# A fused attention and mixture-of-experts kernel: its end in halves, its head reordered, its routing tail in three steps, two products on GpSimd

## The chip, the cores and the metric

One core of a Trainium2 chip runs the whole kernel. The metric is the device time of one execution in microseconds. The core has five engines that run side by side and meet at semaphores: TensorE (PE; PEld is its weight load), VectorE (DVE), ScalarE (ACT), GpSimd (POOL) and SyncE (SP), which here issues most of the DMAs. Each engine works through its own instructions strictly in the order in which the kernel wrote them, so a wait holds up everything behind it on that engine.

## The reference

The input x has 2048 tokens of 128 numbers. It is normalised once; the attention and the experts read the same xn.

```python
xn = layernorm(x)
# attention: 16 heads of 8, causal, T5 relative bias
q, k, v = (xn @ W.T + b for W, b in ((Wq, bq), (Wk, bk), (Wv, bv)))
sim = q @ k.T + rel_emb[bucket(i - j)] * SCALE      # -inf where j > i
s = softmax(sim) @ v @ Wo.T + bo
# experts: 16, the best 2 of each token
top_w, top_e = top_k(softmax(xn @ router_w.T + router_b), 2)   # top_w renormalised
y_e = layernorm((silu(xn @ W1.T) * (xn @ W3.T)) @ W2.T) * ln_g + ln_b
g = silu(sum(top_w * y_e))
out = x + s * g
```

## The kernel before

**Steps.** The attention runs in 160 steps: four groups (`G`) of four heads, and in each group 40 steps (`NS`), one for each pair of a chunk of 512 queries (`c`, four of them: steps 0-3, 4-11, 12-23 and 24-39 of a group) and a tile of 128 keys (`j`). The global number of a step is `at`, its place in the group `u`. In each step TensorE computes four score products into two pairs of PSUM banks (`pe_scores`, L496), VectorE adds the relative bias where the key tile lies near the diagonal (`dve_bias`, L870, a "biased" step), ScalarE takes the exponential (`act_step`, L716), and TensorE multiplies the exponentials of the step before with the values (`pe_pv`, L483). The scores of step `at` stand ahead of the products of step `at - 1` on TensorE. Between the two, `pe_between`, and likewise `act_between`, `dve_between`, `pool_between` and `sync_between`, do what tables of step numbers at the top of the file (L82 to L110) hang on a step. That is the whole schedule: an order written out by hand, without a planner.

**The head (block of each engine, from L1290).** Tokens come in by four DMAs. VectorE computes their statistics (`dve_stats`), GpSimd the inverse deviation, VectorE (chunks 0, 1) or ScalarE (chunks 2, 3) xn. TensorE turns it (`turn`) and projects queries and keys (`queries_keys`, L563). Queries and keys are split into three bf16 parts (`first_parts`, `second_parts`, `dve_rest`, `dve_third`), which SyncE writes to DRAM and reads back as the score operands (`first_group`). A row of shifts, the negative of an estimated row maximum, goes into the same operand: eight windows of 64 keys (`pe_window`, `dve_window`, L811) give the maxima, `dve_first_neg` negates them, `pe_first_shift` (L461) turns them, `dve_first_copy` (L838) copies them, and a DMA of GpSimd (chunks 0, 1) or SyncE (chunks 2, 3) brings them in (`first_shift_dma`, L1170). Windows, shifts, turns of the outputs and of the token rows all use one PSUM bank (`misc_ps`) one after another, counted by `misc_free` and `misc_ready`.

**Routing.** `dve_route` spreads the top-2 choice over steps 3 to 13: maxima in step 3, indices in 4 and 5, the choice in 5, counts on TensorE in step 7, the tiles' starts in 7, each token's slot in 8 (`slot_i`, L1053), and in step 13 the weight row of each expert tile (`wrow_i`) and the two gates (`weight`). GpSimd then scatters the 2048 tokens to their slots in DRAM with 32 indirect DMAs (L1387); SyncE reads four tiles of them back in step 26 (`sync_slots`, L1186), and TensorE turns these in step 28 (`pe_turn`, L525). `FETCH_STEP` is where SyncE loads the first four experts' weights. From step 30 to 127 the loop over 48 expert tiles runs inside the attention: up products in even steps, down products in odd ones.

**The late stretch, group 3.** GpSimd gathers each token's two expert rows (L1397). In `MIX_AT` steps `dve_mix` adds them with the gates, ScalarE takes a tanh in the next step and `dve_gated` makes the gate g in the step after, then its product with the output row (`row_sb`, bias of the output included) and x plus that (L920, L923, L927). `dve_result` multiplies the projected attention with the gate and adds this (L934, L939).

**The end.** After the last products the output of the last chunk is copied (L845), turned, normalised (L857), turned again (L508), copied by ScalarE (L721), projected (L516), combined and sent out (L1239). A test of the sums (`dve_safe`) decides on a second pass with exact maxima, which these inputs don't need.

```python
            if at == ROW_STEP:
                steps.wait()
                steps.did(nc.vector.tensor_tensor(
                    compared[:, :, :], start_e[:, 1:E + 1].unsqueeze(1).to_broadcast([P, MADE_TILES, E]),
                    iota_sb[:, 0:MADE_TILES].unsqueeze(2).to_broadcast([P, MADE_TILES, E]), ALU.is_le))
```

## Time and profile before

| | us |
|---|---|
| median of 3 runs (451.6 to 457.14) | 455.58 |
| the profiled execution | 455.59 |
| its span, first to last instruction | 453.7 |
| TensorE busy | 411.8 |
| ScalarE busy | 317.7 |
| VectorE busy | 282.8 |
| GpSimd busy | 113.1 |

The profiled execution's own time is its span and 1.9 us around it. Busy times overlap; TensorE's mean granted clock over the span was 0.971 of full speed.

### The profile page before, as it was taken

The page shows a single profiled execution, that of the slowest core. Times are in us where ns is not written, and L with a number is a line of the kernel's source. Part 1 is how long each engine was busy: PE and PEld are TensorE (multiplying, and loading weights), DVE is VectorE, ACT ScalarE, POOL GpSimd, SP SyncE. Part 2 cuts the span into 40 slices and gives each one's busy share as a digit, 9 for nine tenths or more (in the row PEclk, how much of TensorE's full clock was granted, in tenths as well). Part 3 has the DMA queues.
Part 4 walks back from the last instruction along what each step waited for, and adds up shares of the span by engine and source line. Part 5 has one row for each costly group of instructions (what it writes and reads, how often), then busy time and mean ns, then how long its engine had stood idle before and what let it go on. Part 6 is the DMA issues. An engine that isn't in the chain of part 4 may idle for free.

```text
span 453.7 us, 8412 instructions
## 1 busy us (share of the span) xinstructions
PE 411.8 (91%) x2855; PEld 177.4 (39%) x2858; DVE 282.8 (62%) x947; ACT 317.7 (70%) x432; POOL 113.1 (25%) x185
## 2 busy tenths in 40 slices
PE   8779797989999999999999999999999988988983
PEld 3323331223455454545544545454454521121322
DVE  4766665444638686765738776766756866467523
ACT  2869654877776777676776867776777778688770
POOL 4220067760011111110111111111111247771000
PEclk9989998999999999999999999999999999699995
DMA  5465279751144964433344884342443001110011
GB/s 153 122 245 190 72 208 283 211 205 46 46 138 156 266 197 138 139 113 109 126 134 152 232 223 161 106 145 88 135 144 110 21 25 52 50 51 19 23 48 30
DMA packets 38501, 58.00 MB, mean 128 GB/s; under 512 B 5362, under 2 KB 28338, under 8 KB 38450
## 3 DMA queue, kind: packets, MB, share of 16 engines
q1 hardware_dynamic: 35488, 52.94, 38.2%
q0 software_dynamic: 2112, 4.21, 3.2%
q8 instruction: 25, 0.41, 0.4%
q10 hardware_dynamic: 852, 0.24, 0.3%
q14 instruction: 24, 0.20, 0.1%
HBM read 43.66 MB, written 13.66 MB: 126 GB/s over the span
## 4 chain that ended last, share of the span: by engine, by line
PE 63%; ACT 15%; DVE 13%; issue 4%; POOL 2%; DMA 2%; DVEq 0%; ACTq 0%; POOLq 0%
PE ps L483 22%; PE ps L496 21%; ACT work L716 13%; PE ps L535 9%; DVE ps L870 4%; PE ps L545 3%; PE ps L469 1%; DVE row_max L811 1%; PE ps L525 1%; PE ps L576 1%; PE ps L516 1%; POOL xnT L1397 1%; PE ps L445 1%; DVE o_sb L845 1%; PE ps L563 1%
## 5 line engine op out<-in xcount | busy, mean ns | idle before, releaser
L716 ACT ACTIVATE work<-ps 128x1024 f32<-128x1024 f32 (+3 forms) x320 | 271.8, 895 | 107.9 <-DVE ps L870 71.5
L496 PE MATMUL ps<-aug 73*128 73x512 bf16 (+3 forms) x640 | 158.4, 357 | 18.4 <-ACT work L716 16.4
L483 PE MATMUL ps<-work,v_aug 128*9 128x512 f32 (+3 forms) x1280 | 151.0, 544 | 0.4 <-ACT work L716 0.4
L870 DVE TENSOR_TENSOR ps<-ps,bias_pm 128x256 f32<-128x256 f32 (+1 forms) x304 | 95.0, 376 | 35.3 <-PE ps L496 34.8
L496 PEld LDWEIGHTS ps<-aug 73*128 73x128 bf16 x640 | 43.7, 98 | 184.1 <-ACT work L716 148.9
L1249 POOL TENSOR_SCALAR y_eps<-y_mv 128x1 f32<-128x1 f32 x48 | 10.7, 223 | 218.7 <-DVE y_mv L888 218.7
L535 PE MATMUL ps<-work 128*128 128x128 f32 x384 | 51.0, 276 | 0.0
L535 PEld LDWEIGHTS ps<-work 128*128 128x128 f32 x384 | 48.4, 192 | 4.0 <-issue 1.0
L1387 POOL DMA_INDIRECT slots_in<-xn,slot_i x32 | 32.0, 1000 | 29.9 <-DVE slot_i L1053 20.5
L876 DVE SCALAR_TENSOR_TENSOR work<-work,ps 128x256 f32<-128x256 f32 x48 | 20.0, 417 | 28.4 <-ACT work L785 28.4
L483 PEld LDWEIGHTS ps<-work,v_aug 128*9 128x9 f32 x1280 | 19.0, 88 | 33.1 <-issue 15.5
L811 DVE TENSOR_REDUCE row_max<-ps 128x8 f32<-128x512 f32 x32 | 22.1, 690 | 15.2 <-PE ps L445 14.8
L1252 POOL TENSOR_TENSOR y_rstd<-y_eps,neg_half 128x1 f32<-128x1 f32 x48 | 27.3, 569 | 8.9 <-POOL y_eps L1249 8.9
L845 DVE COPY o_sb<-ps 128x512 f32<-128x512 f32 x16 | 11.1, 691 | 21.7 <-PE ps L483 21.5
L886 DVE BATCH_NORM_STATS2 y_st<-ps 128x6 f32<-128x128 f32 x48 | 14.1, 294 | 15.8 <-PE ps L545 15.8
L899 DVE SCALAR_TENSOR_TENSOR work<-y_centred,y_rstd,work 128x128 f32<-128x128 f32 x48 | 16.5, 345 | 10.9 <-POOL y_rstd L1252 10.7
L785 ACT ACTIVATE work<-ps 128x256 f32<-128x256 f32 x48 | 18.6, 387 | 2.1 <-PE ps L535 2.0
L890 DVE SCALAR_TENSOR_TENSOR y_centred<-ps,y_mv,work 128x128 f32<-128x128 f32 x48 | 16.8, 351 | 1.7
L1397 POOL DMA_INDIRECT xnT<-slots_out,slot_i x16 | 15.7, 983 | 8.2 <-issue 4.6
L1397 POOL DMA_INDIRECT xn<-slots_out,slot_i x16 | 15.7, 980 | 4.9 <-issue 4.9
L545 PE MATMUL ps<-work,other_hidden 128*128 128x128 f32 x96 | 14.9, 277 | 0.0
L545 PE MATMUL ps<-work 128*128 128x128 f32 x96 | 14.8, 276 | 0.0
(131 smaller groups left out, 291.0 us busy)
## 6 DMA issues: line engine op xcount, KB each, us to landing
work<-in_experts SPq DMA_DIRECT2D x48, 512.0 KB, 3.5
aug<-parts_dram SPq DMA_DIRECT2D x32, 288.0 KB
slots_in<-bias_pm SPq DMA_DIRECT2D x4, 768.0 KB, 7.3
work<-slots_in SPq DMA_DIRECT2D x12, 256.0 KB, 2.9
slots_out<-work SPq DMA_DIRECT2D x48, 64.0 KB, 1.7
parts_dram<-work SPq DMA_DIRECT2D x12, 192.0 KB
bias_pm<-bias_dram SPq DMA_DIRECT2D x4, 512.0 KB, 6.5
x_sb<-in_x SPq DMA_DIRECT2D x4, 256.0 KB, 4.7
```

What stands on the lines that cost most here:

```text
L483: last = nc.tensor.matmul(out_ps[h * COLS:h * COLS + VW, col:CH], v[:, j, h, :], prob[buf][:, h, 0:n], start=(u in FIRST_STEP), stop=(u in ...
L496: nc.tensor.matmul(pair_ps[pair][:, i, 0:n], aug[b][0:ROWS, 1, j // QC, h, j % QC * P:(j % QC + 1) * P], aug[b][0:ROWS, 0, c, h, CH - n:CH ...
L535: last = nc.tensor.matmul(up_ps[:, f * P:(f + 1) * P], expert_w[s % WB][:, f * P:(f + 1) * P], slot_xT[:, s % TB, :], start=True, stop=True)
L545: last = nc.tensor.matmul(down_ps, hidden[s % 2][:, f * P:(f + 1) * P], expert_w[s % WB][:, 2 * FF + f * D:2 * FF + (f + 1) * D], start=(f ...
L716: nc.scalar.activation(prob[buf][:, 2 * pair:2 * pair + 2, 0:n], pair_ps[pair][:, :, 0:n], ACT.Exp).then_inc(s["probs_ready"], 1)
L785: nc.scalar.activation(gate, up_ps[:, 0:FF], ACT.Tanh, scale=0.5).then_inc(gate_ready, 1)
L811: nc.vector.reduce_max(row_max[:, c, :, t:t + WT].rearrange("p h t -> p t h"), misc_ps.rearrange("p (t h k) -> p t h k", t=WT, h=GH), AX.X ...
L870: nc.vector.tensor_tensor(view, view, bias_pm[:, bass.ds(head + h, 1), first:first + n].rearrange("p h n -> p (h n)"), ALU.add).then_inc(s ...
L876: steps.did(nc.vector.scalar_tensor_tensor(out=gate, in0=gate, scalar=1.0, in1=up_ps[:, 0:FF], op0=ALU.add, op1=ALU.mult))
L1252: nc.gpsimd.tensor_tensor(y_rstd[:, s % 2:s % 2 + 1], y_eps[:, :], neg_half[:, 0:1], ALU.pow).then_inc(y_rstd_ready, 1)
L1387: pool.indirect_dma_start(out=slots_in[:, :], out_offset=bass.IndirectOffsetOnAxis(ap=slot_i[:, k, t:t + 1], axis=0), in_=xn[:, t, :], in_ ...
L1397: pool.indirect_dma_start(out=chosen[k][:, t, :], out_offset=None, in_=slots_out[:, :], in_offset=bass.IndirectOffsetOnAxis(ap=slot_i[:, k ...
```

## The change

- **Head.** TensorE's order changes: window 0, the turn of chunk 2, window 1, the values of chunk 0, the first shift, the turn of chunk 3, the logits, window 2; ten zero products (3, 3 and 4) stand between them. The projection of chunk 2 moves into step 0, window 3 into step 0, the shift of chunk 1 into step 1. VectorE's row sum comes ahead of the statistics of chunk 3, and the logits ahead of window 2. ScalarE turns chunk 3 before the second parts of chunk 1.
- **Steps 0 to 18.** Window 4 moves from step 6 to 5; the shift of chunk 3 from step 13 to 15, and each shift's turn on TensorE now stands behind the products of its step, its copy on VectorE behind the routing of its step. The key blocks move from step 12 to 15. The end of the routing is split: the compared rows and their sum in step 13, the three short instructions after them in 15, the gates in 17. The weight fetch moves from step 15 to 18.
- **Later groups.** The window in step 26 of each of the first three groups moves to step 27.
- **Late stretch.** The first mix moves from step 14 to 15. The product with the output row and the addend go from VectorE to GpSimd, behind the gathers. A factor of a half moves into the gates.
- **End.** The last chunk is copied, turned, normalised, projected, combined and sent out in halves of two tiles, in PSUM banks of their own; the test of the sums stands ahead of the norm, and five products whose results nobody reads stand in TensorE's gaps.

```diff
-WINDOW_AT = {u: w for w, u in enumerate((17, 19, 21, 23, 25, 26, 29, 31))}
+WINDOW_AT = {u: w for w, u in enumerate((17, 19, 21, 23, 25, 27, 29, 31))}
 SHIFT_STEP = 33
-FIRST_WINDOW_AT = {6: 4, 7: 5, 10: 6, 11: 7}
-FIRST_SHIFT_AT = {0: 1, 8: 2, 13: 3}
-LAST_PROJECTION = 3
+FIRST_WINDOW_AT = {0: 3, 5: 4, 7: 5, 10: 6, 11: 7}
+FIRST_SHIFT_AT = {1: 1, 8: 2, 15: 3}
+PROJECTION_AT = {0: 2, 3: 3}
...
-KEY_BLOCKS_STEP = 12
+KEY_BLOCKS_STEP = 15
...
-START_STEP, SLOT_STEP, ROW_STEP, FETCH_STEP = 7, 8, 13, 15
+START_STEP, SLOT_STEP, WROW_STEP, ROW_STEP, WEIGHT_STEP, FETCH_STEP = 7, 8, 13, 15, 17, 18
...
-MIX_AT = {LATE + u: c for u, c in zip((14, 21, 25, 29), ORDER)}
+MIX_AT = {LATE + u: c for u, c in zip((15, 21, 25, 29), ORDER)}
...
@@ pe_attention
                     if at == 0 and pair == 1:
                         nc.tensor.wait_ge(logits_ready, 1)
+                        nc.tensor.wait_ge(v_ready, 1)
                     pe_scores(s, g, g % 2, u, pair)
                 pe_between(at)
...
                     pe_pv(s, (at - 1) // NS, group_v((at - 1) // NS), (at - 1) % NS, (at - 1) % P_BUFS)
+                if at in FIRST_SHIFT_AT:
+                    pe_first_shift(FIRST_SHIFT_AT[at])
...
+        def warm_products(count):
+
+            for _ in range(count):
+                nc.tensor.matmul(ps[:, 1, :], key_blocks[:, 0:2, :].rearrange("p h k -> p (h k)"), q_hi[:, 0, :],
+                                 start=True, stop=True)
+
+        def pe_last_chunk():
+            warm_products(3)
+            nc.tensor.wait_ge(att["misc_free"], PRIME + len(USE))
+            nc.tensor.wait_ge(y_centred_ready, LOOP_TILES)
+            for half in range(2):
+                nc.tensor.wait_ge(last_copied, half + 1)
+                for t in range(2):
+                    col = (2 * half + t) * P
+                    last = nc.tensor.transpose(last_turn_ps[half][:, t * P:(t + 1) * P],
+                                               o_sb[(C - 1) % 2][:, col:col + P], ident_sb[:, :])
+                last.then_inc(last_turned, 1)
+            warm_products(2)
+            nc.tensor.wait_ge(safe_sums_ready, 1)
...
@@ GpSimd, behind the gathers
+        def pool_addend(c):
+            tiles = slice(QC * c, QC * (c + 1))
+            nc.gpsimd.wait_ge(gated_ready, ORDER.index(c) + 1)
+            apart(nc.gpsimd)
+            nc.gpsimd.tensor_tensor(mixed[:, tiles, :], gated[:, tiles, :],
+                                    row_sb[:, 0:D].unsqueeze(1).to_broadcast([P, QC, D]), ALU.mult
+                                    ).then_inc(row_part_ready, 1)
+            nc.gpsimd.wait_ge(row_part_ready, ORDER.index(c) + 1)
+            apart(nc.gpsimd)
+            nc.gpsimd.tensor_tensor(x_sb[:, tiles, :], x_sb[:, tiles, :], mixed[:, tiles, :],
                                     ALU.add).then_inc(addend_ready, 1)
...
@@ dve_between
             if at in FIRST_SHIFT_AT:
-                if FIRST_SHIFT_AT[at] > 1:
-                    dve_first_neg(FIRST_SHIFT_AT[at])
+                dve_first_neg(FIRST_SHIFT_AT[at])
+            dve_route(at, steps)
+            if at in FIRST_SHIFT_AT:
                 dve_first_copy(steps, FIRST_SHIFT_AT[at])
-            dve_route(at, steps)
...
+        def dve_last_chunk(steps):
...
+            nc.vector.wait_ge(att["pv_done"], PRIME + G * NS)
+            for half in range(2):
+                cols = slice(half * (CH // 2), (half + 1) * (CH // 2))
+                nc.vector.tensor_copy(o_sb[(C - 1) % 2][:, cols], out_ps[:, cols]).then_inc(last_copied, 1)
...
+            dve_safe(steps, c)
+            steps.wait()
+            nc.vector.tensor_reduce(safe_sum[:, :], safe_sums[:, :], AX.X, ALU.min).then_inc(safe_sums_ready, 1)
+            steps.did(nc.vector.reciprocal(l_rcp[:, :, :], l_all[:, tiles, heads]))
...
@@ TensorE, the head
-            turn(2)
             pe.wait_ge(row_ready, 1)
             pe.wait_ge(key_blocks_ready, 1)
             pe.wait_ge(first_ready[0], 1)
             pe_window(att, 0, 0, USE["window", 0, 0])
+            turn(2)
+            zero_products(out_ps, 3)
+            pe_window(att, 0, 1, USE["window", 0, 1])
             pe_values(0)
-            pe_window(att, 0, 1, USE["window", 0, 1])
-            queries_keys(2)
             pe_first_shift(0)
+            zero_products(out_ps, 3)
             turn(3)
+            zero_products(out_ps, 4).then_inc(out_zeroed, 1)
+            pe_logits()
             pe.wait_ge(first_ready[0], 2)
             pe_window(att, 0, 2, USE["window", 0, 2])
-            pe_logits()
-            pe_window(att, 0, 3, USE["window", 0, 3])
             pe_logits_turn()
...
@@ VectorE, the head
+            dve_row()
             dve_stats(steps, 3)
-            dve_row()
...
-            dve_third(1)
-            for w in range(2, 4):
-                dve_window(att, steps, 0, w, USE["window", 0, w])
-            dve_first_neg(1)
+            dve_third(1, (0,))
             dve_logits()
+            dve_window(att, steps, 0, 2, USE["window", 0, 2])
+            dve_third(1, (1,))
```

## Rows read from the trace of the kernel before

**Rows 1.** Busy time by stretch, in the expert loop (stretch, length, engines, PEclk, DMA).

```profile
160.00:265.00 105.00, 102.19 (x774) 52.45 (x773) 71.77 (x236) 75.80 (x105) 15.82 (x40) 1.00 0.50 152
```

**Rows 2.** Waits of SyncE's queue (who waited for what: us, times, longest).

```profile
SPq L1186 <- DMA slots_in<-xn,slot_i: 9.8, 1, 9.8
```

**Rows 3.** Timeline, from slot numbers to turned token rows (start, us, engine line op).

```profile
57.89 0.18 DVE L1053 CAST slot_i<-slot_f 128x32 int32<-128x32 f32 x1
...
101.65 4.92 SPq L1186 DMA_DIRECT2D work<-slots_in  x2
...
105.56 0.60 PE L525 MATMUL ps<-ident_sb,work 128*128 128x128 f32 x4
```

**Rows 4.** DMA issues between 101 and 106 us (count, KB, us to landing).

```profile
work<-slots_in SPq DMA_DIRECT2D x1, 256.0 KB, 2.7
```

**Rows 5.** Timeline, steps 6 to 8 of group 0.

```profile
45.73 0.69 DVE L811 TENSOR_REDUCE row_max<-ps 128x8 f32<-128x512 f32 x1
...
55.28 1.90 PE L483 MATMUL ps<-work,v_aug 128*9 128x512 f32 x8
55.39 0.28 DVE L838 CAST first_shift_p<-ps 16x128 bf16<-16x128 f32 x1 [0.51 <-PE ps L461]
```

**Rows 6.** First bias, shift row of chunk 1, step 4; landing from the line's view.

```profile
26.48 1.42 DVE L870 TENSOR_TENSOR ps<-ps,bias_pm 128x256 f32<-128x256 f32 x4
...
28.45 0.53 POOL L1170 DMA_DIRECT2D aug<-first_shift_p  x1 [4.58 <-DVEq L840]
...
38.12 1.04 PE L496 MATMUL ps<-aug 73*128 73x512 bf16 x4
...
DMA to landing us min/median/max: 1.8/2.4/6.0
```

**Rows 7.** Timeline, steps 12 to 16 of group 0.

```profile
67.29 0.95 DVE L978 TENSOR_TENSOR key_blocks<-work,head_sb 128x768 bf16<-128x768 bf16 x1
...
69.25 0.96 DVE L1056 TENSOR_TENSOR routing<-start_e,iota_sb 128x768 f32<-128x768 f32 x1 [0.25 <-DVE first_shift_p L838]
...
72.94 3.77 ACT L716 ACTIVATE work<-ps 128x1024 f32<-128x1024 f32 x4 [3.82 <-DVE ps L870]
...
78.87 3.77 ACT L716 ACTIVATE work<-ps 128x1024 f32<-128x1024 f32 x4 [2.16 <-DVE ps L870]
```

**Rows 8.** Waits between 106 and 366 us (us in total, times, longest).

```profile
PE ps L469 <- DVE row_max L811: 2.2, 2, 1.1
```

**Rows 9.** Timeline, third chunk's addend and the bias of step 28, group 3.

```profile
411.48 0.69 DVE L927 TENSOR_TENSOR x_sb<-x_sb,xnT 128x512 f32<-128x512 f32 x1
...
412.09 1.42 DVE L870 TENSOR_TENSOR ps<-ps,bias_pm 128x256 f32<-128x256 f32 x4
```

**Rows 10.** GpSimd's copies and small products by line; its last gather; VectorE's third result.

```profile
L1382 POOL COPY q_hi<-work x4: 612/615/623, 29.0 to 37.8; 128x512 bf16<-128x512 bf16 x4
...
L1376 POOL TENSOR_TENSOR minus_mean<-minus_mean,rstd x2: 200/201/202, 12.6 to 18.1; 128x4 f32<-128x4 f32 x2
...
409.55 0.95 POOL L1397 DMA_INDIRECT xn<-slots_out,slot_i  x1 [0.30 <-issue]
...
435.01 0.69 DVE L934 SCALAR_TENSOR_TENSOR xnT<-ps,xn 128x512 f32<-128x512 f32 x1 [3.20 <-PE ps L516]
```

**Rows 11.** Timeline, the end.

```profile
440.39 1.05 PE L483 MATMUL ps<-work,v_aug 128*9 128x512 f32 x8 [0.36 <-ACT work L716]
...
443.84 0.20 DVE L1078 TENSOR_SCALAR is_safe<-l_all 128x64 f32<-128x64 f32 x1
...
443.95 1.04 PE L508 MATMUL ps<-ident_sb,o_all 128*128 128x128 f32 x4 [1.04 <-DVE o_all L857]
...
445.03 0.59 ACT L721 COPY work<-ps 128x512 f32<-128x512 f32 x1 [4.69 <-PE ps L508]
...
445.80 2.05 PE L516 MATMUL ps<-w_sb,work 128*128 128x128 f32 x8 [0.60 <-ACTq L723]
...
449.51 0.37 SPq L1239 DMA_DIRECT2D out<-xnT  x1
```

More of the change, by code:

```diff
@@ L688, in pe_attention @@
             nc.tensor.transpose(safe_ps, safe_sum[:, :], ident_sb[:, :]).then_inc(safe_sums_turned, 1)
-            pe_project(s, C - 1, c, USE["project", c])
+            for half in range(2):
+                nc.tensor.wait_ge(last_norm_ready, half + 1)
+                for t in range(2):
+                    last = nc.tensor.transpose(last_o_ps[half][:, t * P:(t + 1) * P],
+                                               o_all[:, QC * ORDER[-1] + 2 * half + t, :], ident_sb[:, :])
+                last.then_inc(last_oT_in_psum, 1)
+            for half in range(2):
+                nc.tensor.wait_ge(last_oT_ready, half + 1)
+                for t in range(2):
+                    col = (2 * half + t) * P
+                    last = nc.tensor.matmul(last_ps[half][:, t * P:(t + 1) * P], oT[(C - 1) % 2][:, col:col + P],
+                                            w_sb[:, 3, :], start=True, stop=True)
+                last.then_inc(last_in_psum, 1)
         def pe_exact_group(s, g, b):
@@ L1341, in _ @@
                 sync_between(at)
-            sync_result(att, ORDER[-1])
+            for half in range(2):
+                sync.wait_ge(last_result_ready, half + 1)
+                first = QC * ORDER[-1] + 2 * half
+                sync.dma_start(out[first * P:(first + 2) * P, :].rearrange("(t p) d -> p t d", p=P),
+                               mixed[:, first:first + 2, :]).then_inc(att["result_out"], 16)
             with sync.If(redo_needed(sync)):
@@ L1400, in _ @@
                             ).then_inc(chosen_in[c], 16)
-            for at in range(UP_LAST + 1, G * NS):
-                pool_between(at)
+            for c in ORDER:
+                pool_addend(c)
             with pool.If(redo_needed(pool)):
@@ L1504, in _ @@
                 act_between(at)
-            act_to_o(att, C - 1, USE["to_o", ORDER[-1]])
+            for half in range(2):
+                act.wait_ge(last_oT_in_psum, half + 1)
+                nc.scalar.copy(oT[(C - 1) % 2][:, half * (CH // 2):(half + 1) * (CH // 2)], last_o_ps[half]
+                               ).then_inc(last_oT_ready, 1)
             with act.If(redo_needed(act)):
@@ L1550, in _ @@
                 dve_between(at, steps)
[L1551 to L1562 removed]
+            dve_last_chunk(steps)
             again = Steps(nc.vector, exact_done)
```

105 lines of the change are left out of this document (62 added, 43 removed).

## The prediction

> **What bounds the kernel now.** I read the busy time by stretches first, then the waits, then the timeline around each edit, and the end last. In the expert loop TensorE is busy for 102.2 of 105 us at the full clock [rows 1]: time is won there only where it stands idle. Before the loop, SyncE waits 9.8 us for GpSimd's scatter of the token rows before it can read the first rows back [rows 2]. The slot numbers are ready at 58.07, 32 indirect DMAs follow, the read is issued at 101.65 [rows 3] and lands 2.7 us later [rows 4], at 104.35. TensorE takes these rows up at 105.56 [rows 3], in order, in step 28. So the scatter has only 1.2 us of slack, and step 28 can't come earlier than the slot numbers allow, whatever is won between them.
>
> **Head, steps 0 to 8.** VectorE's row sum goes ahead of the statistics, and the third projection and the fourth window leave the stretch before step 0. Laid out by engine, the last thing before the first bias is still VectorE: window 2 (0.69, as the one of [rows 5]) and half of a third part (0.7, an estimate from that width). I get the first bias at 26.05 instead of 26.48 [rows 6], 0.4 earlier. The ten zero products added here run where TensorE waits for ScalarE or VectorE; they cost nothing unless the wait behind them is shorter than I think: 0 to 2.4 (ten of 0.24, an eighth of the set of 1.90 at 55.28 [rows 5]; nothing below 0, as the clock is full there already). I take 0.
>
> What is given back: the shift row of chunk 1 is now made in step 1 behind the products of step 0, so that GpSimd issues its DMA at about 32.6 instead of 28.45 [rows 6]. Landing took between 1.8 and 6.0 us [rows 6], the slow one among the zero blocks on SyncE's queue, and these move later as well. With 1.8 it lands at 34.4, early; with 6.0 at 38.6, when step 4 at 38.12 [rows 6] is 0.5 late. I take 0.4 late, nearest to the row that shared the queue with the zero blocks. Queued behind that wait on TensorE are the products of step 3, and on VectorE the copy and the top-8 indices.
>
> Window 4 moves from step 6 to step 5: its 0.69 of VectorE [rows 5] now stands ahead of the indices and the expert choice. For that, the transposes in step 6 no longer wait for it. But between the exponentials of steps 6 and 7 ScalarE has the copy of the values (0.6, an estimate from a copy of that width [rows 11]) and a small exponential, so that I lay step 7 where it was (between 0.6 won and 1.0 lost). In step 8 the slot numbers no longer stand behind the copy at 55.39, which waited 0.51 for TensorE and took 0.28 [rows 5]; with some 0.2 until the next one starts, 1.0. So the slot numbers come 1.0 earlier (bounds: 0.4 later and 1.7 earlier).
>
> **Steps 9 to 16: rows, key blocks, weights.** Now VectorE does key blocks (0.95 at 67.29), shift, the two 0.96 instructions from 69.25 and eight short ones, before the bias of step 14; ScalarE idles 3.82 and starts at 72.94 [rows 7]. Afterwards only the two big ones stand there. I lay step 14 at 69.2, 3.8 earlier; key blocks, negation and three short ones go to step 15, the weights to step 17, in gaps of VectorE, which waits for scores there. The half-rate stretch behind the idle time goes too, so step 16 starts at 74.2 instead of 78.87 [rows 7]: 4.7. The window taken out of step 26 gives one more. SyncE reads the rows late in any case, behind 16 part DMAs, so the later fetch costs nothing.
>
> **Step 28 takes most of it back.** TensorE would be there 5.7 earlier, at 99.9. The token rows land at 104.35 - 1.0 = 103.35. It waits 3.5 us, with the products of step 27 and all later scores behind it, so 105.56 becomes 103.35: 2.2 won. Then comes half rate: the eight products at 55.28 took 1.90 after an idle stretch, at the lower of the two clock levels, 1.2 GHz, and those at 440.39 took 1.05 at 2.4 GHz [rows 5, 11]: 0.85 a set, and such a stretch holds nearly two, 1.5. Bounds of that price: 0 and 2.7. Net 0.7.
>
> **Expert loop.** In steps 26 of groups 1 and 2 TensorE waits 1.1 us for a window's reduction before it can reuse the bank, 2.2 in two waits [rows 8]. At step 27 the window has no such follower. TensorE is the bound, so the idle time is won; but VectorE has 0.69 more ahead of the tile's statistics, and I take off 0.3 each time: 1.6 (0.8 to 2.2).
>
> **Late mixing.** Row product and addend (0.69 each) leave VectorE. For the third chunk the bias at 412.09 starts directly behind the addend ending at 412.17 [rows 9], and its scores were there 0.7 before; the same happens 9.6 us later for the fourth. Two times 0.7 is 1.4 (0 to 2.8). For the first two VectorE waits for scores anyway. The first mix keeps its place in VectorE's queue: no bias lies in step 15; ScalarE's tanh goes behind an exponential, 0 to 0.6 lost (an exponential of that width is a copy's 0.59 [rows 11]), and I take 0, as VectorE waits for scores behind it. GpSimd's eight products have no row: 128x512 copies took 0.615, a 128x4 product 0.201 [rows 10]: 0.6 is the lower bound, and 26 the upper, if that product grew with its columns. I take 1.2, two copies; then all are done 8 us after they can be, long before the results.
>
> SBUF — State Buffer, section "Who interferes with whom", in the Trainium skill speaks against this part: a VectorE instruction with two SBUF inputs and a GpSimd one that reads SBUF exclude each other for the whole instruction. No run here shows it; it would take back up to one GpSimd product for each mix that meets one, about 1.2 in all. The skill's GPSIMD Engine Reference, section 3.1 (Elementwise), gives 2.6 cycles an element at 1.2 GHz, by which I estimate 1.1 us for one product; the sum would stay.
>
> **The end.** From the last products' end, 441.44, to the DMA's issue at 449.51 is 8.07 [rows 11]. The halved copies end 0.45 and 0.87 behind it, the second pair of transposes at 1.35. But four short VectorE instructions of the safety test (0.20 the first [rows 11], with gaps 0.9) now come before the norm instead of beside the next transposes. The norm ends at 3.0 and 3.25, transposes at 3.4 and 3.7, copies (0.59 for all [rows 11], so 0.35 a half) at 3.8 and 4.2, and the projections, 2.05 in one piece now [rows 11], take 0.55 a half if the clock stays full: 4.45 and 5.0. Four half-width results of 0.4 with 0.1 between end at 6.4. That is 1.65; half as large a last DMA gives an estimated 0.15: 1.8. If the clock falls all the same, each projection takes 1.03 and the end comes at 7.0: 1.2 won. Bounds 0.5 and 2.5.
>
> **Sum.** 0.7 + 1.6 + 1.4 + 1.8 = 5.5. The profiled execution took 455.59 (span 453.7, 1.9 around it) and the median of the runs is 455.58, the same; 455.6 - 5.5 = **450.1**, 1.2% less.
>
> **Rivals.**
> 1. *Step 28 doesn't wait.* If the slot numbers come some 4.5 earlier, 5.7 instead of 0.7 stands: 445.1. For it: step 8 was full of waits. Against it: VectorE itself fills steps 4 to 8. Chance 0.16.
> 2. *The shift row lands behind the zero blocks*, 8 us after issue, at 40.5: step 4 is 2.4 late, slot numbers 1.4 late, token rows at 105.75, and with the half rate 1.7 is lost where I won 0.7: 452.5. Chance 0.12; the 6.0 row speaks for it.
> 3. *GpSimd's products last.* They start behind the last gather, which ends at 410.50, and VectorE's third result, at 435.01 [rows 10], needs six of them: above 4.1 us each VectorE waits, and everything behind it. The last result, which I lay at 446, needs all eight, so the time is 450.1 + 8 times the price - 35.5: past the time before at 5.1 us each, past 2% at 6.3, and 470 at 7. Only the far bound speaks for it. Chance 0.05.
> 4. *The end isn't kept at full clock* and the safety test takes the rest: 0.5 instead of 1.8, 451.4. The product of 1.04 at 443.95 [rows 11], after an idle stretch, speaks for it. Chance 0.07.
>
> The forecast has 0.60, with 447.5 to 453 as its own range. All together: 445 to 456; the upper end is the sum of the far bounds (slot numbers 0.4 late and the half rate at 2.7: 1.9 lost; 0.8, 0 and 0.5 won). About 2% is what a measurement of this kernel tells from no change. Faster by more than that (below 446.5): rival 1 and a little of the forecast, 0.19. Slower: rival 3 and a little, 0.06. Else 0.75.
>
> **What would show it.** Right: the exponential of step 14 near 69, the one of step 16 near 74; slot numbers near 57; then a wait of TensorE of over 2 us before the transposes of the token rows, near 103, and half rate behind it; no wait of the transposes in step 26; VectorE's last chunk issuing its DMA 6 to 7 us behind the last products. Wrong: token rows before 101, or no wait there; exponentials of step 4 after 40; GpSimd products above 4 us; a TensorE at half rate in the last projections.

## The result

The changed kernel takes 456.52 us (median of 20 runs, 453.8 to 462.91), the kernel before 453.2 in the runs made beside them (20, 450.91 to 457.14). The ratio is 1.0063, with a 95% interval of 1.0035 to 1.0091: 0.6% slower, 2.9 us, where 5.5 us less had been forecast. The profiled execution has a span of 455.9 us (458.08 in all), that of before 453.7. Ratios here and below leave disturbed runs out, medians don't, so that the two can differ by a few tenths of a per cent.

Where the two part is read from the timeline of ScalarE: the start of a step's first exponential, as a difference to the kernel before in us. Three of the runs below stand beside it: the products back on VectorE, the products on GpSimd behind the mixes, and the fastest kernel.

| step | before | changed | products on VectorE | products after mixes | loop two later |
|---|---|---|---|---|---|
| 0 | 27.32 | +0.89 | -0.72 | -0.80 | -0.51 |
| 4 | 38.76 | +2.20 | +0.56 | +0.43 | -0.80 |
| 8 | 54.18 | +2.16 | -0.10 | -0.23 | -1.46 |
| 16 | 78.87 | -3.14 | -5.42 | -5.55 | -6.78 |
| 27 | 103.13 | -3.77 | -6.11 | -6.83 | -7.56 |
| 31 | 113.18 | +2.52 | -1.58 | -2.05 | -7.65 |
| 72 | 221.17 | +1.95 | -2.89 | -2.80 | -8.37 |
| 112 | 326.45 | +1.48 | -4.31 | -2.63 | -9.13 |
| 149 | 414.71 | -1.71 | -5.83 | -5.82 | -10.28 |
| 151 | 419.48 | +2.80 | -5.83 | -5.82 | -11.01 |
| 159 | 438.40 | +4.24 | -5.84 | -6.20 | -9.55 |
| span | 453.7 | +2.2 | -7.5 | -8.2 | -11.6 |

Each column is one execution, and these scatter by some us: the products on VectorE took 448.05 in theirs, 451.28 in the median. So the table shows where time goes; how much a part is worth is taken from the ratios. The first three columns behind "before" have the same code up to step 135, and yet the changed kernel's own profile lies 1.6 us behind the other two from the first step on; that late start is no effect of the change.

Two places stand out. Between steps 27 and 31 each of the first three columns behind "before" loses over 4 us. Between steps 149 and 151 the changed kernel alone loses 4.5.

**Step 28.** TensorE after the change, from its timeline; these rows answer to [rows 3].

```profile
101.04 1.04 PE L505 MATMUL ps<-aug 73*128 73x512 bf16 x4
105.50 0.65 PE L534 MATMUL ps<-ident_sb,work 128*128 128x128 f32 x4 [3.43 <-DMA work<-slots_in]
106.09 1.36 PE L492 MATMUL ps<-work,v_aug 128*9 128x512 f32 x8
```

Slot numbers and the read of the token rows, from the timelines of VectorE and SyncE.

```profile
58.91 0.18 DVE L1095 CAST slot_i<-slot_f 128x32 int32<-128x32 f32 x1
...
102.74 0.38 SPq L1269 DMA_DIRECT2D work<-slots_in  x1
```

The waits of SyncE's queue; [rows 2] had 9.8 here.

```profile
SPq L1269 <- DMA slots_in<-xn,slot_i: 5.9, 1, 5.9
```

Busy time by stretch (columns as in [rows 1]): the wait, what follows it, and the stretch behind step 150.

```profile
100.00:106.00 6.00, 2.57 (x18) 0.84 (x16) 2.12 (x5) 3.24 (x4) 0.52 (x1) 1.00 0.48 173
106.00:114.00 8.00, 8.00 (x36) 2.98 (x34) 2.12 (x5) 3.73 (x5) 0.00 (x0) 0.57 0.13 33
420.00:428.00 8.00, 6.79 (x29) 2.06 (x30) 3.09 (x8) 5.55 (x8) 2.54 (x2) 0.57 0.00 0
```

TensorE comes to step 28 at 102.07 and waits 3.43 us for the token rows. Over the 8 us behind the wait the granted clock is 0.57 (nearly all of the stretch at the lower level, 1.2 GHz), and by step 31 the 3.8 us won are gone and 2.5 more. SyncE's shorter wait is no gain: SyncE only comes there later. The slot numbers come 1.0 us later than before, of which 0.9 is this execution's late start. The scatter itself runs from there at its own pace, 32 indirect DMAs with 1.28 us from one to the next (1.31 before).

**The last mix.** VectorE in the kernel before, from its timeline, directly behind the rows of [rows 9]: the same mix, in two groups of four instructions.

```profile
413.42 0.86 DVE L908 TENSOR_SCALAR xn<-xn,weight 128x128 f32<-128x128 f32 x4
414.32 1.14 DVE L912 SCALAR_TENSOR_TENSOR xnT<-xnT,weight,xn 128x128 f32<-128x128 f32 x4
```

VectorE after the change.

```profile
410.38 1.59 DVE L908 TENSOR_TENSOR ps<-ps,bias_pm 128x256 f32<-128x256 f32 x4 [0.76 <-PE ps L505]
412.58 3.97 DVE L946 TENSOR_SCALAR xn<-xn,weight 128x128 f32<-128x128 f32 x4 [0.61 <-DMA xn<-slots_out,slot_i]
416.59 3.04 DVE L950 SCALAR_TENSOR_TENSOR xnT<-xnT,weight,xn 128x128 f32<-128x128 f32 x4
419.56 1.41 DVE L908 TENSOR_TENSOR ps<-ps,bias_pm 128x256 f32<-128x256 f32 x4
```

GpSimd in the same stretch.

```profile
411.04 1.29 POOL L965 TENSOR_TENSOR xnT<-xn,row_sb 128x512 f32<-128x512 f32 x1
412.52 1.26 POOL L970 TENSOR_TENSOR x_sb<-x_sb,xnT 128x512 f32<-128x512 f32 x1 [0.18 <-POOL xnT L965]
413.75 1.27 POOL L965 TENSOR_TENSOR xnT<-xn,row_sb 128x512 f32<-128x512 f32 x1
415.20 1.28 POOL L970 TENSOR_TENSOR x_sb<-x_sb,xnT 128x512 f32<-128x512 f32 x1 [0.18 <-POOL xnT L965]
416.43 1.26 POOL L965 TENSOR_TENSOR xnT<-xn,row_sb 128x512 f32<-128x512 f32 x1
417.87 1.35 POOL L970 TENSOR_TENSOR x_sb<-x_sb,xnT 128x512 f32<-128x512 f32 x1 [0.18 <-POOL xnT L965]
```

ScalarE and TensorE behind it.

```profile
420.34 1.51 ACT L754 ACTIVATE work<-ps 128x768 f32<-128x768 f32 x2 [5.39 <-DVE ps L908]
```

```profile
421.21 1.89 PE L505 MATMUL ps<-aug 73*128 73x512 bf16 x4 [4.72 <-ACT work L754]
```

Eight instructions of VectorE that took 2.0 us now take 7.0. The first starts at 412.58 and ends at 413.87, just behind the product of GpSimd that ran from 412.52 to 413.78; only where GpSimd pauses 0.18 us between two products, and behind the last of them, does VectorE get one done at its old price: five take 1.25 to 1.35 us each, three 0.28 to 0.34. GpSimd's products keep their 1.27 us. The biases behind the mix come late, ScalarE waits 5.39, TensorE 4.72 and then works at the lower clock.

### The profile page after: what moved, and what is told of

The parts are those of the page before. It is cut to its first block, busy times and chain, and to the rows that moved or that the text cites. A ratio compares the mean times of both kernels' runs of the same rounds, so it can differ in the third digit from the quotient of the medians.

```text
span 455.9 us, 8450 instructions
## 1 busy us (share of the span) xinstructions
PE 414.9 (91%) x2869; PEld 179.7 (39%) x2873; DVE 282.6 (62%) x943; ACT 318.0 (70%) x433; POOL 121.3 (27%) x193
## 4 chain that ended last, share of the span: by engine, by line
PE 59%; POOL 14%; DVE 8%; ACT 7%; issue 7%; DMA 4%; DVEq 0%; POOLq 0%; ACTq 0%
PE ps L505 19%; PE ps L492 19%; PE ps L544 9%; POOL slots_in L1474 7%; ACT work L754 6%; PE ps L554 4%; POOL xnT L1484 3%; POOL xn L1484 3%; DVE ps L908 2%; PE ps L591 2%; DMA aug<-first_shift_p 1%; PE ps L534 1%; PE ps L478 1%; DVE xn L946 1%; PE ps L454 1%
## 5 line engine op out<-in xcount | busy, mean ns | idle before, releaser
L492 PE MATMUL ps<-work,v_aug 128*9 128x512 f32 (+3 forms) x1280 | 149.4, 539 | 0.4 <-ACT work L754 0.4
L883 DVE COPY o_sb<-ps 128x512 f32<-128x512 f32 x15 | 10.4, 691 | 22.4 <-PE ps L492 22.2
L1484 POOL DMA_INDIRECT xnT<-slots_out,slot_i x16 | 15.3, 957 | 8.2 <-issue 4.6
```

Of the source, the lines that this page charges most:

```text
L492: last = nc.tensor.matmul(out_ps[h * COLS:h * COLS + VW, col:CH], v[:, j, h, :], prob[buf][:, h, 0:n], start=(u in FIRST_STEP), stop=(u in ...
L1484: pool.indirect_dma_start(out=chosen[k][:, t, :], out_offset=None, in_=slots_out[:, :], in_offset=bass.IndirectOffsetOnAxis(ap=slot_i[:, k ...
```

## The experiments

Each time is the median of its runs; the ratio is to the kernel before on the same chip, with its 95% interval. Runs are compared through these ratios; the changed kernel's is 1.0063.

### Products on VectorE, and behind the mixes

```diff
-            for c in ORDER:
-                pool_addend(c)
...
+            steps.did(nc.vector.tensor_tensor(mixed[:, tiles, :], gated[:, tiles, :],
+                                              row_sb[:, 0:D].unsqueeze(1).to_broadcast([P, QC, D]), ALU.mult))
+            steps.wait()
+            nc.vector.tensor_tensor(x_sb[:, tiles, :], x_sb[:, tiles, :], mixed[:, tiles, :],
+                                    ALU.add).then_inc(addend_ready, 1)
```

> Theory: GpSimd's six products that run beside the mix of the last chunk hold VectorE back. With both products on VectorE the four scalings take about 0.9 us in all and not 3.97, the four sums about 1.2 and not 3.04, ScalarE doesn't wait 5.4 us at 420 and the half-rate stretch behind it goes; the time is 4 to 6 us below the changed kernel, about 451 to 452. Rival: the gathered rows come late and the mix would be late in any case: the time stays within 1 us of the changed kernel.

The second leaves the products on GpSimd, with a wait ahead of them.

```diff
+            pool.wait_ge(mixed_ready, C)
             for c in ORDER:
                 pool_addend(c)
```

> GpSimd keeps all eight products but waits for the fourth mix. Theory: as in the run with the products on VectorE, the eight instructions of the last mix take about 2.1 us and not 7.0; the products end some 11 us later, before the results need them; the time is 4 to 6 us below the changed kernel, 451 to 452. Rival: the products then meet the third and fourth gated sums, the biases and the results and only move the loss: less than 2 us won.

Measured: 451.28 us, ratio 0.9947 (0.9913 to 0.9981), and 451.53 us, 0.9924 (0.9881 to 0.9967). Both are faster than the kernel before; against the changed kernel they win 1.0063 - 0.9947 = 1.2% and 1.4%, 5.3 and 6.3 us. With the products on VectorE, its timeline has the last mix as it was, and the clock over 8 us there is full.

```profile
407.59 0.86 DVE L945 TENSOR_SCALAR xn<-xn,weight 128x128 f32<-128x128 f32 x4
```

```profile
412.00:420.00 8.00, 7.08 (x52) 2.47 (x48) 3.97 (x10) 6.71 (x10) 0.00 (x0) 1.00 0.00 0
```

The second run tells more. VectorE, from its timeline: the last mix, biases, the gated sum; then GpSimd's products beside them.

```profile
408.55 0.87 DVE L946 TENSOR_SCALAR xn<-xn,weight 128x128 f32<-128x128 f32 x4 [0.69 <-DMA xn<-slots_out,slot_i]
409.46 1.14 DVE L950 SCALAR_TENSOR_TENSOR xnT<-xnT,weight,xn 128x128 f32<-128x128 f32 x4
410.94 1.43 DVE L908 TENSOR_TENSOR ps<-ps,bias_pm 128x256 f32<-128x256 f32 x4 [0.35 <-PE ps L505]
413.80 1.50 DVE L958 SCALAR_TENSOR_TENSOR xn<-xn,xnT 128x512 f32<-128x512 f32 x1 [1.43 <-ACT xn L835]
```

```profile
410.81 1.27 POOL L965 TENSOR_TENSOR xnT<-xn,row_sb 128x512 f32<-128x512 f32 x1 [3.89 <-DVE xnT L950]
...
413.48 1.27 POOL L965 TENSOR_TENSOR xnT<-xn,row_sb 128x512 f32<-128x512 f32 x1
414.93 1.50 POOL L970 TENSOR_TENSOR x_sb<-x_sb,xnT 128x512 f32<-128x512 f32 x1 [0.18 <-POOL xnT L965]
```

The biases at 410.94, one operand of which lies in PSUM, take 1.43 beside a product, as without one. The gated sum at 413.80, both of whose operands lie in SBUF, takes 1.50 instead of 0.69, and the product that starts during its second half 1.50 instead of 1.27. The two differ in their operation as well, so one more pair is needed. The fastest kernel, whose run stands further down, has the same operation at the same size both ways; VectorE's sum of two SBUF operands and its product with one operand in PSUM, then GpSimd's products beside them:

```profile
416.23 1.39 DVE L981 TENSOR_TENSOR xnT<-xnT,x_sb 128x512 f32<-128x512 f32 x1
...
420.74 0.69 DVE L977 TENSOR_TENSOR xnT<-ps,xn 128x512 f32<-128x512 f32 x1 [2.32 <-PE ps L525]
```

```profile
415.80 1.27 POOL L970 TENSOR_TENSOR x_sb<-x_sb,xnT 128x512 f32<-128x512 f32 x1 [0.18 <-POOL xnT L965]
...
420.14 1.28 POOL L965 TENSOR_TENSOR xnT<-xn,row_sb 128x512 f32<-128x512 f32 x1
```

So it is where the operands lie that decides here, not GpSimd being busy.

### Each part of the change alone

The products on GpSimd, the end, and the window, each put into the kernel before by itself.

```diff
-            for at in range(UP_LAST + 1, G * NS):
-                pool_between(at)
+            for c in ORDER:
+                pool_addend(c)
```

> The kernel before with this one part of the change: row product and addend on GpSimd, the halves folded into the weights. Theory: the six products behind the last gather meet the fourth mix there too; its eight instructions take about 7 us and not 2, half rate may follow, and the time rises by 3 to 6 us over the kernel before, to 456 to 459. Rival: only together with the other parts does the mix become late; alone the part wins the 1.4 us that were predicted, 452.

```diff
-            act_to_o(att, C - 1, USE["to_o", ORDER[-1]])
+            for half in range(2):
+                act.wait_ge(last_oT_in_psum, half + 1)
...
-            dve_result(att, steps, C - 1, c, USE["project", c])
+            dve_last_chunk(steps)
```

> The kernel before with the last chunk's end in halves alone. Theory: it wins about 2 us as the two traces say (1.8 by the prediction), 451.5, the clock full until the last projection. Rival: without the other parts the end begins at another point of the clock, falls to half rate and wins 0.5.

```diff
-WINDOW_AT = {u: w for w, u in enumerate((17, 19, 21, 23, 25, 26, 29, 31))}
+WINDOW_AT = {u: w for w, u in enumerate((17, 19, 21, 23, 25, 27, 29, 31))}
```

> The kernel before with the window moved from step 26 to 27 alone. Theory: 1.3 us are won in each of groups 1 and 2 as the traces show, 2.6 in all, 451. Rival: what is won there is given back where the expert weights land late, at steps 53 and 91 to 93: less than 1 us won.

Measured, of 453.71 before: products 458.84, ratio 1.0117 (1.0075 to 1.0159), 5.3 us lost; end 452.41, 0.9986 (0.995 to 1.0022), 0.6 won and not told from nothing; window 449.14, 0.9909 (0.9881 to 0.9937), 4.1 won. The products alone, VectorE's timeline:

```profile
415.04 3.92 DVE L909 TENSOR_SCALAR xn<-xn,weight 128x128 f32<-128x128 f32 x4
418.99 3.04 DVE L913 SCALAR_TENSOR_TENSOR xnT<-xnT,weight,xn 128x128 f32<-128x128 f32 x4
```

The same 7 us: the collision needs nothing else of the change. The end, in its profile, wins 1.8 us between the start of the last exponential and the last instruction (438.40 to 453.7 before, 440.12 to 453.6 here); the runs agree with that and with the expected 0.5 alike. The old end isn't always as long as in the profile before, though. With the window alone the same stretch, with the old end, takes 13.9 us and not 15.3: its last projections, which took 2.05 in [rows 11], run at the full clock. TensorE there:

```profile
441.22 1.13 PE L516 MATMUL ps<-w_sb,work 128*128 128x128 f32 x8 [0.33 <-ACTq L723]
```

So the end wins 0.4 to 1.9 us, by the clock that the old end would have had.

The window wins more than either theory said. In its profile groups 1 and 2 win 1.3 us each. Step 27 of group 0 comes 1.3 us earlier too, but TensorE then waits 1.08 us in step 28 for the token rows, and 0.4 is left at step 31. That makes 3.0, within the interval of the 4.1 (2.9 to 5.4); nothing shows what more there is.

The head alone, all its edits up to step 18 and nothing else:

```diff
-FIRST_WINDOW_AT = {6: 4, 7: 5, 10: 6, 11: 7}
-FIRST_SHIFT_AT = {0: 1, 8: 2, 13: 3}
-LAST_PROJECTION = 3
+FIRST_WINDOW_AT = {0: 3, 5: 4, 7: 5, 10: 6, 11: 7}
+FIRST_SHIFT_AT = {1: 1, 8: 2, 15: 3}
+PROJECTION_AT = {0: 2, 3: 3}
...
```

> The kernel before with the head's edits alone (zero products, projection, window and shift row moved, rows, key blocks and weights in three steps); the windows, the products and the end stay as they were. Theory: step 16 starts 5.5 us earlier, but step 28 waits for the scatter and step 31 is only 0.5 to 1 us earlier, half rate behind the wait included; the time is 452.5 to 453.5. Rival: the head's gain is kept and the time falls by 4 or more, below 449.5.

Measured: 454.73 us, ratio 0.9984 (0.9942 to 1.0027), 0.7 won, not told from nothing; the rival's 4 us lie outside the interval. Window and end together, the last two of the three diffs above, with the old head:

> The kernel before with the window at step 27 and the end in halves, nothing else of the change. Theory: both add up, 4.1 and 1.3 us by their own runs, so about 448.5, below the changed kernel with its products on VectorE (451.3). Rival: the two don't add up, as each run alone had another share of the stretches at half rate and of late weights: 450 to 451.5.

Measured: 449.84 us, ratio 0.9916 (0.9873 to 0.9959), 3.8 won. That is what the window wins alone; whether the end adds to it can't be told.

### The scatter

Half of the scatter left out, in the changed kernel, with SyncE's wait for it halved to match:

```diff
-                for k in range(TOP):
+                for k in range(1):
                     pool.indirect_dma_start(
                         out=slots_in[:, :], out_offset=bass.IndirectOffsetOnAxis(ap=slot_i[:, k, t:t + 1], axis=0),
```

> Leaves out the scatter of each token's second choice (16 of 32 indirect DMAs), so those slots stay zero. Theory: the scatter alone holds step 28; without half of it TensorE takes up the token rows at about 102 without a wait, the half-rate stretch at 106.7 goes, and the time falls by 5 to 6 us, to 451. Rival: weights or SyncE's order hold step 28 as well: the wait stays above 2 us and the time falls by less than 2.

Measured: 448.33 us, ratio 0.9873 (0.982 to 0.9925), 8.6 below the changed kernel. TensorE in step 28, without a wait ahead:

```profile
98.84 0.60 PE L534 MATMUL ps<-ident_sb,work 128*128 128x128 f32 x4
```

Step 31 starts 6.47 us earlier than before, against 2.05 with the whole scatter in the run with the products after the mixes. So the wait and the stretch behind it take 4.4 us in this pair of executions; the changed kernel's own loses 6.3 in the same steps. Another limit stands close behind the scatter, though: SyncE issues the read of the rows at 92.79, directly behind the weights of the first four experts, and the rows land at 98.72, only 0.12 us before TensorE takes them up.

The weights matter with the whole scatter too. In five profiles with the old head (the kernel before, and the runs with products, end, window, or window and end alone) SyncE's read goes out 2.25 to 2.33 us behind the issue of the last scatter DMA, in seven with the new head (the changed kernel, both runs that move its products, the later zero blocks, the zero products in step 28, and the loop two steps later with either engine's products) 2.6 to 3.9. With the new head the read follows the landing of the fourth expert's weights by 0.4 to 0.8 us each time (102.35 and 102.74 in the changed kernel); with the old one, where that landing is recorded, it lies 4.0 to 4.3 us ahead of the read. SyncE now starts to load these weights at 92.91 and not at 88.11, beside the last scatter DMAs. So the scatter seems to end later for it, by 0.4 to 1.7 us; no run moves the weights alone, and so this cause isn't shown.

Further on, the profile of the run with half the scatter shows a limit that not every execution meets: ahead of the up products of four expert tiles TensorE waits, 3.1 us in all, for something that the timeline doesn't name. It is the tile's weights: each of these waits ends 0.09 us behind the landing of an expert's weights that took 7.6 to 10.4 us. In the run with the products on VectorE the slowest landing is 6.5 in this stretch, and it lacks these waits; the changed kernel has two, 1.3 us in all. Timeline of TensorE for the last two, then the landing of the weights from 235 to 272 us (us from issue; least, median, most):

```profile
261.79 1.13 PE L544 MATMUL ps<-work 128*128 128x128 f32 x8 [0.83 <-issue]
...
267.03 1.13 PE L544 MATMUL ps<-work 128*128 128x128 f32 x8 [1.00 <-issue]
```

```profile
DMA to landing us min/median/max: 3.3/4.2/10.4
```

Zero products in that wait, on top of the run with the products after the mixes:

```diff
+            if at == TILE_STEP - 2:
+                zero_products(up_ps, 12)
             if at in TURN_AT:
```

> The run with the products after the mixes, and twelve zero products on TensorE ahead of the transposes of step 28, 2.9 us at 0.24 each. Theory: TensorE stays busy in the wait, the stretch at half rate at 102 goes, step 31 comes 1.7 us earlier and the time falls by 1.5 against that run, to 450. Rival: the clock falls in the rest of the wait all the same, or the zero products delay the transposes: no gain or up to 1 us lost.

Measured: 448.44 us, ratio 0.9864 (0.981 to 0.9918), against 0.9924 without them; the intervals overlap, so the 0.6% isn't settled by the runs. The traces show the stretch at the lower clock gone. TensorE without the zero products:

```profile
102.40 1.03 PE L534 MATMUL ps<-ident_sb,work 128*128 128x128 f32 x4 [3.43 <-DMA work<-slots_in]
103.36 1.90 PE L492 MATMUL ps<-work,v_aug 128*9 128x512 f32 x8
```

with them, and its stretch behind the wait:

```profile
104.47 0.66 PE L534 MATMUL ps<-ident_sb,work 128*128 128x128 f32 x4 [1.23 <-DMA work<-slots_in]
105.06 1.04 PE L492 MATMUL ps<-work,v_aug 128*9 128x512 f32 x8
```

```profile
104.00:112.00 8.00, 7.53 (x52) 3.04 (x52) 2.89 (x7) 4.70 (x7) 0.00 (x0) 1.00 0.12 34
```

The set of eight that takes 1.90 us behind 3.43 us of idle TensorE takes 1.04 where the zero products left 1.23 us of the wait. Between steps 27 and 31 that execution loses 3.6 us and not 4.8, so 1.2 of the 1.7 expected; step 31 itself comes no earlier (1.57 us ahead of the kernel before, not 2.05), as this execution had already lost 1.7 us more by step 8. One execution of each kernel carries this. A wait that is as short by itself does the same: the 1.08 us of the window alone, without zero products, had no lower clock behind it.

### The shift row

The changed kernel's GpSimd issue, TensorE's wait, and the landing of its two shift rows and the two of SyncE, from two timelines and the line's view; they answer to [rows 6].

```profile
33.61 0.53 POOL L1253 DMA_DIRECT2D aug<-first_shift_p  x1 [11.03 <-DVEq L878]
```

```profile
40.34 1.02 PE L505 MATMUL ps<-aug 73*128 73x512 bf16 x4 [1.56 <-DMA aug<-first_shift_p]
```

```profile
DMA to landing us min/median/max: 1.8/1.8/6.5
```

```diff
-            sync.wait_ge(zeros_set, 1)
...
-            for c in range(2, C):
-                first_group(c)
+            first_group(2)
+            sync.wait_ge(zeros_set, 1)
...
+            first_group(3)
```

> SyncE writes the zero blocks behind the third chunk's parts and not before them. Theory: the second shift row no longer lands 6.5 us after its issue but under 3, step 4's products start at about 39 and not 40.3, slot numbers, scatter and the turn of the token rows come 1 us earlier, the time falls by 1. Rival: step 4 isn't what sets the slot numbers, the choice of experts on VectorE is: slot numbers move by less than 0.3 us and the time stays.

Measured: 452.81 us, ratio 0.9996 (0.9962 to 1.003), 3.0 us below the changed kernel where 1 was expected. The rows land quickly now, and step 4 has no wait.

```profile
DMA to landing us min/median/max: 1.6/1.8/1.8
```

Slot numbers come at 54.98, TensorE takes up the token rows at 102.21. In the run with the products after the mixes, which started alike, these are 56.52 and 102.40: of 1.5 us won by the slot numbers 0.2 reaches the rows, and in both SyncE's read follows the landing of the fourth expert's weights (99.14 and 99.13) by 0.4 to 0.6 us. The wait of 1.5 us at step 4 is in the profile of every kernel here with the new head and the zero blocks early. In those of the changed kernel and of the one with zero products in step 28 a stretch at the lower clock follows it (3.4 us from 41.8, 6.8 us from 40.3); with the products on VectorE, behind the mixes or with half the scatter none does, and with the zero blocks late there was no wait. That can be the rest of the 3 us, but the runs don't part it from the 1.5.

### The loop two steps later

On top of the products after the mixes and the later zero blocks:

```diff
-TILE_STEP = 30
+TILE_STEP = 32
...
-MIX_AT = {LATE + u: c for u, c in zip((15, 21, 25, 29), ORDER)}
+MIX_AT = {LATE + u: c for u, c in zip((17, 23, 27, 31), ORDER)}
```

> The changed kernel with GpSimd's products behind the fourth mix, the zero blocks behind the third chunk's parts, the expert loop two steps later (32 in place of 30) and the mixes at steps 17, 23, 27, 31. Theory: step 30 takes up the token rows without a wait and the half-rate stretch at 102 goes, so 3 to 5 us are won over the run with the products after the mixes: 446 to 448. Rival: the loop's end and with it the last gather come some 5 us later, the fourth mix becomes the wait, and the time stays at 451.

Measured: 445.51 us, ratio 0.9827 (0.9786 to 0.9867): 7.8 us below the kernel before, the fastest of all, and by the ratios 4.4 below the run with the products after the mixes, as the first theory said (3 to 5). TensorE takes the token rows up in step 30 without a wait, and the clock stays full.

```profile
102.86 0.60 PE L534 MATMUL ps<-ident_sb,work 128*128 128x128 f32 x4
```

```profile
103.00:111.00 8.00, 7.48 (x56) 2.66 (x58) 4.22 (x13) 6.03 (x9) 0.00 (x0) 1.00 0.11 33
```

Which part of it does it? The same two lines on top of the run with window and end, so with the old head and the products on VectorE:

> The run with the window at 27 and the end in halves, with the loop two steps later as in the fastest run so far, and the mixes at 17, 23, 27, 31; the head stays that of the kernel before. Theory: with the old head the scatter hardly holds step 28, so the later loop wins at most 1 us: about 448, and the head's edits are worth the 2 to 3 us by which the fastest run (445.5) lies below it. Rival: the later loop and mixes themselves win, also with the old head: 445.5 or less, and the head's edits are worth nothing.

The fastest kernel with the products on VectorE:

```diff
-            pool.wait_ge(mixed_ready, C)
-            for c in ORDER:
-                pool_addend(c)
...
+            nc.vector.tensor_tensor(x_sb[:, tiles, :], x_sb[:, tiles, :], mixed[:, tiles, :],
+                                    ALU.add).then_inc(addend_ready, 1)
```

> The fastest run so far (head of the change, loop two later, mixes at 17, 23, 27, 31) with both products on VectorE instead of on GpSimd behind the mixes. Theory: with the mixes two steps later VectorE's two extra instructions a chunk stand ahead of biases in the last steps, and the time lies 0.5 to 2 us above the fastest run, 446 to 447.5, still far below the run with the old head (452.8): the head's edits carry the gain. Rival: the place of the products is what parts the fastest run from the one with the old head, and the time is near 452.

The run with the products after the mixes, the mixes alone moved:

```diff
-MIX_AT = {LATE + u: c for u, c in zip((15, 21, 25, 29), ORDER)}
+MIX_AT = {LATE + u: c for u, c in zip((17, 23, 27, 31), ORDER)}
```

> The run with the products after the mixes, with the mixes at 17, 23, 27, 31 and the loop where it is. Theory: the mixes' place wins nothing by itself; the later loop, which takes the wait out of step 28, made the fastest run fast: about 451.5 here. Rival: later mixes alone bring the time to 447 or below.

Measured: old head 452.84, ratio 0.9964 (0.9931 to 0.9996); new head, products on VectorE 447.43, 0.9859 (0.9815 to 0.9903); mixes alone 450.05, 0.9927 (0.9898 to 0.9956). The mixes' place wins nothing (0.9924 without it). With the old head the later loop seems to cost 0.5% instead of winning up to 1 us (0.9964 against 0.9916, intervals that overlap): a miss, whose cause stays open. With the loop at 32 the head and the zero blocks' place together are worth 1.0% (4.8 us) with the products on VectorE, and 1.4% in the fastest kernel; against the old head with its better loop, at 30, it is 0.6% and 0.9%, 2.6 and 4.0 us. With the loop at 30 the head alone won 0.7 us, but without the zero blocks' place, and no run has the two alone there. So the ratios don't tell how much the loop's place adds. The traces do: at step 27 the fastest kernel is 0.7 us ahead of the run with the products after the mixes, at step 31 5.6.

## Why the prediction was wrong

- **The step that failed: late mixing.** The prediction had 1.4 us won by taking row product and addend from VectorE; alone, that part loses 5.3. The price of one product, taken as 1.2 us, was right (1.27), and so was "long before the results". It failed at "then all are done 8 us after they can be": the working asked only who waits for the products, not who runs beside them. They start when the last gather is issued, and that gather is what the fourth mix waits for, so that five of the six products of the first three chunks stand exactly beside that mix. SBUF — State Buffer, section "Who interferes with whom", in the Trainium skill has the rule: a VectorE instruction with two SBUF inputs, or in a two-port mode, which a scaling by a column (TENSOR_SCALAR) can take, and a GpSimd one that reads SBUF exclude each other for the whole instruction. This trace agrees, with eight instructions at 7.0 us instead of 2.0. The prediction allowed it "up to one GpSimd product for each mix that meets one, about 1.2 in all". The unit was wrong: not one product for a mix but one for most of its instructions, as GpSimd has its next product ready when VectorE has its next instruction. Five instructions at 1.2 and three at their own 0.28 would have given 6.8 instead of 2.0. This one term is most of the miss: with the products behind the mixes the change wins 3.4 us, with them on VectorE 2.4, where the other three terms of the sum made 4.1.
- **Nothing covered it.** The biases of step 150 stand behind the mix on VectorE, and ScalarE and TensorE follow them, 5.39 and 4.72 us. The prediction's third rival let the products be late for the results at over 4.1 us each; none of the rivals had them harm the mix.
- **Step 28 was right but for its weights.** Forecast: step 16 near 74.2, TensorE at step 28 at 99.9, a wait of 3.5, the token rows at 103.35, half rate behind it, 0.7 won. With the products after the mixes: 73.3, 99.0, 3.43, 102.40 and 4.4 us lost, wait and half rate together. The head alone: 0.7 won, as forecast, though the interval reaches from 2.6 won to 1.2 lost. The first rival, no wait at step 28, is ruled out as a description of this kernel, and its worth is shown by the fastest one. The slot numbers were forecast 1.0 us earlier; they are 1.4 earlier there, and 1.0 later in the changed kernel's profile, which began 0.9 late. Not borne out is "so the later fetch costs nothing": with the new head the read of the token rows follows the landing of the weights and lies 0.4 to 1.7 us further behind the scatter than before. No run moves the fetch alone, so that it is the fetch stays argued.
- **The shift row: size right, what follows it left out.** 0.4 late was taken; the products of step 4 start 0.4 to 0.6 us later than before in the profiles with the products on VectorE, after the mixes, with half the scatter and with the zero products. TensorE waits 1.5 us for it there, as it comes earlier itself. The 6.0 us of [rows 6] was this very row: it took that long before the change too, and 6.4 to 6.5 now, issued 3.5 us later. In the changed kernel's profile step 4 started at 40.34, which looks like the 40.5 of the second rival, but 0.9 of it is the late start. Half rate came on top, for which the prediction had no term. That the run with the late zero blocks wins 3 us says that the row had weight.
- **Window: mechanism right, size too small.** 1.6 was forecast in groups 1 and 2, with 0.3 off each for VectorE; each gives the whole 1.3. Alone, group 0 adds 0.4 of its 1.3; in the changed kernel that third goes into the wait at step 28, as the prediction had it. Late expert weights, which it didn't have, take back 1.3 us in the changed kernel's profile and 2.3 in that of the window alone.
- **End: the new end right, the old one taken at its longest.** From the last products' end to the last DMA's issue 6.4 us were forecast (8.07 before, [rows 11]). The changed kernel's TensorE, VectorE and SyncE:

```profile
444.64 1.05 PE L492 MATMUL ps<-work,v_aug 128*9 128x512 f32 x8 [0.36 <-ACT work L754]
...
449.57 1.16 PE L725 MATMUL ps<-w_sb,work 128*128 128x128 f32 x8 [0.24 <-ACT work L1597]
```

```profile
451.65 0.42 DVE L1203 TENSOR_TENSOR xnT<-xnT,x_sb 128x256 f32<-128x256 f32 x1
```

```profile
452.10 1.50 SPq L1428 DMA_DIRECT2D out<-xnT  x1
```

  452.10 - 445.69 = 6.41, and eight projections in 1.16 us are those of a full clock ([rows 11] had 2.05), so the fourth rival fell. But the 8.07 are the old end at the lower clock in one execution; with the window alone the old end took 6.75 (437.26 to 444.01). So the 1.65 of the working was there to win against the one execution and 0.3 against the other, which fits the 0.6 of the runs, not told from nothing.

The four parts alone sum to 0.7 + 4.1 + 0.6 - 5.3 = 0.1 us won, the whole loses 2.9. The intervals of the four reach 1.3 to 1.9 us to either side, so the 3.0 between the two aren't clear of noise. Nor need the parts be independent: the group 0 window and the head spend the same slack of step 28, and the shift row's half rate and late weights come and go between executions.

## What to carry to other kernels

When work is moved to an idle engine, ask first what runs beside it, not only when its result is needed: GpSimd's products were needed by nobody for a long time and cost VectorE five us, and one wait that put them behind the last mix gave that back. A gain ahead of a transfer that paces the kernel is lost at its consumer until that is moved too: with the expert loop at step 30 the run with the products after the mixes was 6.8 us ahead of the kernel before at step 27 and 2.0 at step 31, with the loop at 32 the fastest kernel 7.6 and 7.7. A wait of TensorE can cost more than its length: behind 3.4 us the work ran at half rate, behind 1.08 it didn't. And a saving must be priced against more than one execution: the old end took 8.07 us in the one that was read and 6.75 in another.

## What was not expected of the hardware

- GpSimd and VectorE don't share the loss. In the 7 us of collision GpSimd's products went from 1.27 to at most 1.35 us, VectorE's instructions from 0.21 and 0.28 us to 0.99 and 0.76 on average. GpSimd had started first each time. In the fastest kernel VectorE's sum at 421.57, with both operands in SBUF, kept its 0.69 us, and the product that GpSimd started 0.03 us behind it took 1.80.
- The shift row of chunk 1, a DMA of 16 rows of 128 bf16 numbers (4 KB), took 1.6 us to land with the zero blocks late, and 6.5 in the changed kernel, where SyncE had issued the four zero blocks in the 3.5 us before it (768 KB each, 8.0 us to landing).
- Twelve zero products ahead of a wait kept TensorE at full clock through a rest of 1.23 us, where an idle 3.4 us was followed by the lower level in the changed kernel and in both runs that only moved its products.
